# Two value fills moved into the first two attention units, key heads two units later, and smaller changes beside it

### What is the reference?

```python
# attention: 32 query heads, 8 key/value heads of 128, window of 128 keys, DIM 512
q, k, v = x @ wq, x @ wk, x @ wv                 # by head
q, k = rope(q, pos), rope(k, pos)
scores = einsum('bqhgd,bshd->bhgqs', q, k) * HEAD_DIM ** -0.5
scores = where((j <= i) & (j > i - 128), scores, finfo.min)
attn = softmax(scores)
x = layernorm(x + einsum('bhgqs,bshd->bqhgd', attn, v) @ wo)
# FFN, hidden 1376, every linear with a rank-16 adapter: x @ w.T + 2 * (x @ a.T) @ b.T
x = layernorm(x + lora(silu(lora(x, w1)) * lora(x, w3), w2))
```

### What was edited?

The second pair of value heads is projected in units 0 and 1 (before: 2 and 4), and key heads 2 and 3 in units 2 and 3 (before: 0 and 1); the chunks of weights follow that order. The last weight split ahead of unit 0 is moved behind the first row maximum on VectorE, and ahead of unit 0's exponentials on ScalarE. The halo mask, in every first block of a head, is a float addition (0 or the lowest float) in place of a predicated copy. The reciprocals of the row sums go to unused columns of the scores' PSUM banks. FFN chunks use ten raw slots: five more lie over the rotated queries and keys, and are first filled once the scores that read those are done.

```diff
@@ -51,13 +51,13 @@
 
 BANK = 512
 WIDE = 1024
-RAW_SLOTS, SPLIT_SLOTS = 5, 9
+RAW_SLOTS, FFN_RAW_SLOTS, SPLIT_SLOTS = 5, 10, 9
 
 Q_FILLS = Q_HEADS // 2
 V_CHUNKS = KV_HEADS // 2
 LEAD = 3
-KEYS_AT = [-1, -1, 0, 1, 5, 7, 10, 13]
-VALUES_AT = [(-1, -1), (2, 4), (8, 9), (12, 13)]
+KEYS_AT = [-1, -1, 2, 3, 5, 7, 10, 13]
+VALUES_AT = [(-1, -1), (0, 1), (8, 9), (12, 13)]
 OUTS_AT = [3, 4, 5, 6, 7, 9, 10, 11, 12, 13, 14, 14, 15]
 OUT_PARTS = Q_HEADS // 2
 PAIRED = 4
@@ -125,7 +125,7 @@
 
 
 SPLIT_LIMITS = {-1: 6, 0: 2, 1: 2, 2: 2, UNITS - 1: 1}
-AFTER_FILL = [0, 1, 0, 1, 1, 1, 1]
+AFTER_FILL = [0, 1, 0, 1, 1, 1, 0]
 
 
 def last_up(n):
@@ -162,6 +162,29 @@
 
 
 SPLITS, STEP_SPLITS = splits_by_period()
+FIRST_SPLITS = SPLITS[-1][1 + sum(AFTER_FILL):]
+FIRST_FFN = CHUNK_NO[FFN_CHUNKS[0]]
+NEW_RAW_SLOTS = FFN_RAW_SLOTS - RAW_SLOTS
+RAW_AT_NEW = [RAW_SLOTS + n for n in (2, 3, 0, 4, 1)]
+SCORES_BEFORE = dict(zip(RAW_AT_NEW, [3 * BLOCKS, 6 * BLOCKS, 7 * BLOCKS, UNITS, UNITS]))
+
+
+def raw_place(c):
+
+    if c < FIRST_FFN:
+        return c % RAW_SLOTS
+    n = (c - FIRST_FFN) % FFN_RAW_SLOTS
+    return c % RAW_SLOTS if c < FIRST_FFN + RAW_SLOTS else RAW_AT_NEW[n - RAW_SLOTS] if n >= RAW_SLOTS else (FIRST_FFN + n) % RAW_SLOTS
+
+
+RAW_AT = [raw_place(c) for c in range(len(CHUNKS))]
+RAW_USE = [RAW_AT[:c + 1].count(RAW_AT[c]) for c in range(len(CHUNKS))]
+
+
+def raw_before(c):
+
+    earlier = [p for p in range(c) if RAW_AT[p] == RAW_AT[c]]
+    return CHUNKS[earlier[-1]] if earlier else None
 
 
 def attention_and_ffn(nc, x_rows, x_cols, weights, rope, outside, merging, ident, out):
@@ -185,12 +208,14 @@
         w_hi = sb(ctx, "w_hi", [P, SPLIT_SLOTS, WIDE], f32r)
         w_lo = sb(ctx, "w_lo", [P, SPLIT_SLOTS, WIDE], f32r)
         id_sb = sb(ctx, "id_sb", [P, P])
-        outside_sb = sb(ctx, "outside_sb", [P, SUBS, P], i32)
+        outside_sb = sb(ctx, "outside_sb", [P, SUBS, P])
         merging_sb = sb(ctx, "merging_sb", [P, PAIR, SUB], i32)
-        none_before = sb(ctx, "none_before", [P, P])
         cos_sin = sb(ctx, "cos_sin", [P, 2, SEEN])
 
 
+        ffn_raw_ctx = ExitStack()
+        w_raw_more = sb(ffn_raw_ctx, "w_raw_more", [P, NEW_RAW_SLOTS, WIDE])
+        ffn_raw_ctx.close()
         q_rot = sb(ctx, "q_rot", [P, 2, BLOCKS * SUBS, GROUP, SUB])
         k_rot = sb(ctx, "k_rot", [P, KV_HEADS, SEEN])
         v_hi = sb(ctx, "v_hi", [P, SEEN_BLOCKS, KV_HEADS * HEAD], f32r)
@@ -199,7 +224,6 @@
         by_cos = sb(ctx, "by_cos", [P, 2, BANK])
         neg_max = sb(ctx, "neg_max", [P, SUBS])
         sums = sb(ctx, "sums", [P, SUBS])
-        inv_sums = sb(ctx, "inv_sums", [P, SUBS])
         probs = sb(ctx, "probs", [P, SUBS, P])
         pt_hi = sb(ctx, "pt_hi", [P, GROUP, P])
         pt_lo = sb(ctx, "pt_lo", [P, GROUP, P])
@@ -254,11 +278,12 @@
         tile_banks = [ps_proj[0][:, :], ps_proj[1][:, :], ps_scores[:, 0:BANK], ps_scores[:, BANK:2 * BANK]]
         ps_turn, ps_low, ps_g, ps_low2 = ps_o, ps_pt, ps_pt, ps_o
         scores = ps_scores[:, :].rearrange("p (a c) -> p a c", a=SUBS // PAIR)
+        inv_sums = ps_scores[:, BANK - SUBS:BANK]
         pt_by_head = ps_pt[:, :].rearrange("p (s h q) -> p h s q", s=SUBS, h=GROUP)
 
 
         x_loaded = [sem(f"x_loaded{k}") for k in range(KD)]
-        w_loaded = [sem(f"w_loaded{r}") for r in range(RAW_SLOTS)]
+        w_loaded = [sem(f"w_loaded{r}") for r in range(FFN_RAW_SLOTS)]
         rows_loaded, rope_loaded, rules_loaded, ident_loaded = sem("rows_loaded"), sem("rope_loaded"), sem("rules_loaded"), sem("ident_loaded")
         const_set, ones_set, stored = sem("const_set"), sem("ones_set"), sem("stored")
 
@@ -289,8 +314,10 @@
         def split_slot(chunk):
             return CHUNK_NO[chunk] % SPLIT_SLOTS
 
-        def raw_slot(chunk):
-            return CHUNK_NO[chunk] % RAW_SLOTS
+        def raw_of(chunk, cols):
+
+            r = RAW_AT[CHUNK_NO[chunk]]
+            return w_raw[:, r, cols] if r < RAW_SLOTS else w_raw_more[:, r - RAW_SLOTS, cols]
 
         def plain_no(chunk):
 
@@ -350,14 +377,16 @@
         def _(sp):
             def load_w(c):
 
-                if c >= RAW_SLOTS:
-                    before = CHUNKS[c - RAW_SLOTS]
-                    if before in STACKED:
-                        sp.wait_ge(stack_split, stacked_no(before) + 1)
-                    else:
-                        sp.wait_ge(w_split, plain_no(before) + 1)
+                before = raw_before(c)
+                if before is None:
+                    if c >= FIRST_FFN:
+                        sp.wait_ge(scores_done, SCORES_BEFORE[RAW_AT[c]])
+                elif before in STACKED:
+                    sp.wait_ge(stack_split, stacked_no(before) + 1)
+                else:
+                    sp.wait_ge(w_split, plain_no(before) + 1)
                 wide = WIDTH[CHUNKS[c][0]]
-                sp.dma_start(w_raw[:, c % RAW_SLOTS, 0:wide], weights[c, :, 0:wide]).then_inc(w_loaded[c % RAW_SLOTS], 16)
+                sp.dma_start(raw_of(CHUNKS[c], slice(0, wide)), weights[c, :, 0:wide]).then_inc(w_loaded[RAW_AT[c]], 16)
 
             for k in range(KD):
                 sp.dma_start(x_raw[:, k, :], x_cols[k, :, :]).then_inc(x_loaded[k], 16)
@@ -694,10 +723,10 @@
 
                 c = CHUNK_NO[chunk]
                 wide = WIDTH[chunk[0]]
-                act.wait_ge(w_loaded[raw_slot(chunk)], 16 * (c // RAW_SLOTS + 1))
+                act.wait_ge(w_loaded[RAW_AT[c]], 16 * RAW_USE[c])
                 if c >= SPLIT_SLOTS:
                     act.wait_ge(*used(CHUNKS[c - SPLIT_SLOTS]))
-                act.activation(w_hi[:, split_slot(chunk), 0:wide], w_raw[:, raw_slot(chunk), 0:wide], ACT.Copy).then_inc(w_hi_done, 1)
+                act.activation(w_hi[:, split_slot(chunk), 0:wide], raw_of(chunk, slice(0, wide)), ACT.Copy).then_inc(w_hi_done, 1)
 
             def drain(fill):
 
@@ -791,6 +820,8 @@
                 drain(fill)
                 for chunk in splits_after(n):
                     split_w(chunk)
+            for chunk in FIRST_SPLITS:
+                split_w(chunk)
             for u in range(UNITS):
                 places = split_places(u)
                 if u:
...
...
@@ -916,14 +947,14 @@
 
             def split_w(chunk):
 
-                c, s, r = CHUNK_NO[chunk], split_slot(chunk), raw_slot(chunk)
+                c, s = CHUNK_NO[chunk], split_slot(chunk)
                 dve.wait_ge(w_hi_done, c + 1)
                 if chunk in STACKED:
                     second = slice(SECTION, 2 * SECTION)
                     cols = slice(0, WIDTH[chunk[0]])
-                    low(w_hi[second, s, cols], w_raw[second, r, cols], w_hi[second, s, cols].bitcast(f32), stack_split)
+                    low(w_hi[second, s, cols], raw_of(chunk, cols)[second, :], w_hi[second, s, cols].bitcast(f32), stack_split)
                     return
-                raw, hi = w_raw[:, r, 0:WIDTH[chunk[0]]], w_hi[:, s, 0:WIDTH[chunk[0]]]
+                raw, hi = raw_of(chunk, slice(0, WIDTH[chunk[0]])), w_hi[:, s, 0:WIDTH[chunk[0]]]
                 if chunk[0] == "lora_a":
                     raw, hi = (v.rearrange("p (k c) -> p k c", k=KD)[:, :, WHOLE:P] for v in (raw, hi))
                     low(hi, raw, hi.bitcast(f32), w_split)
@@ -974,19 +1005,17 @@
                 dve.wait_ge(row_merged, u + 1)
                 if b == 0:
 
-                    dve.wait_ge(const_set, 2)
-                    dve.copy_predicated(all_rows, outside_sb[:, :, :].rearrange("p (a b) c -> p a b c", b=PAIR),
-                                        none_before[:, :].unsqueeze(1).unsqueeze(1).broadcast_to([P, SUBS // PAIR, PAIR, P])
-                                        ).then_inc(halo_masked, 1)
+                    dve.tensor_tensor(all_rows, all_rows, outside_sb[:, :, :].rearrange("p (a b) c -> p a b c", b=PAIR),
+                                      ALU.add).then_inc(halo_masked, 1)
                     dve.wait_ge(halo_masked, u // BLOCKS + 1)
                 dve.tensor_reduce(neg_max[:, :].rearrange("p (a b) -> p a b", b=PAIR), all_rows, AX.X, ALU.max,
                                   negate=True).then_inc(max_done, 1)
 
             def normalise(u):
                 dve.wait_ge(exp_done, u + 1)
-                dve.reciprocal(inv_sums[:, :], sums[:, :]).then_inc(inv_done, 1)
+                dve.reciprocal(inv_sums, sums[:, :]).then_inc(inv_done, 1)
                 dve.wait_ge(inv_done, u + 1)
-                dve.tensor_tensor(probs[:, :, :], probs[:, :, :], inv_sums[:, :].unsqueeze(2).broadcast_to([P, SUBS, P]),
+                dve.tensor_tensor(probs[:, :, :], probs[:, :, :], inv_sums.unsqueeze(2).broadcast_to([P, SUBS, P]),
                                   ALU.mult).then_inc(probs_done, 1)
 
             def split_pt(u):
@@ -1066,7 +1095,6 @@
                     low(g_lo[:, i % G_SLOTS, :], gate[:, i % 2, :], g_hi[:, i % G_SLOTS, :].bitcast(f32), g_split)
 
             dve.memset(ones[:, :], 1.0).then_inc(ones_set, 1)
```

(10 more changed lines are left out.)

### What did one profiled run look like?

One profiled execution on the slowest core, in us unless ns is written; L12 is line 12 of the kernel. 1 busy time (PEld: TensorE's weight loads), 2 busy tenths in 40 slices (PEclk: granted clock), 3 DMA queues, 4 the chain that ended last, 5 costly groups with the idle time before them and its releaser, 6 DMA issues.

```text
span 248.7 us, 4272 instructions; the slowest of 8 cores (246.0 to 248.7 us)
## 1 busy us (share of the span) xinstructions
PE 234.9 (94%) x1524; PEld 210.6 (85%) x1524; DVE 192.0 (77%) x284; ACT 150.5 (61%) x325; POOL 127.4 (51%) x121
## 2 busy tenths in 40 slices
PE   7989969999999999999999999999999999999990
PEld 3979869898999989989989999887768999998960
DVE  2477996988989989979899887949677366687654
ACT  3486585597497396676874947537734346567311
POOL 0039998988769949948798659533300000000001
PEclk9999979999999999999999999999999999999997
DMA  6994642335435635564326410297122048888002
GB/s 164 302 315 144 181 156 88 127 88 165 131 101 163 179 110 170 147 187 132 105 92 191 144 62 4 79 284 237 56 78 70 33 102 229 241 233 282 19 0 84
DMA packets 11973, 35.30 MB, mean 142 GB/s; under 512 B 1456, under 2 KB 1584, under 8 KB 11952
## 3 DMA queue, kind: packets, MB, share of 16 engines
q1 hardware_dynamic: 11952, 35.03, 47.0%
HBM read 34.50 MB, written 0.52 MB: 141 GB/s over the span
## 4 chain that ended last, share of the span: by engine, by line
PE 38%; DVE 26%; issue 12%; ACT 12%; DMA 9%; POOL 1%; SPq 1%; ACTq 0%; DVEq 0%; POOLq 0%
DVE w_lo L911 10%; DMA w_raw<-weights 9%; PE ps_proj L389 4%; PE ps_proj L391 4%; PE ps_proj L390 4%; ACT w_hi L700 4%; ACT probs L735 3%; PE ps_scores L488 3%; PE ps_outs L390 3%; PE ps_outs L391 3%; PE ps_outs L389 3%; PE ps_proj L475 3%; DVE pt_lo L911 2%; DVE o_lo L911 2%; PE ps_pt L498 2%
## 5 line engine op out<-in xcount | busy, mean ns | idle before, releaser
L911 DVE TENSOR_TENSOR w_lo<-w_raw,w_hi 128x1024 fp32r<-128x1024 f32 (+1 forms) x64 | 86.1, 1352 | 11.7 <-ACT w_hi L700 11.4
L700 ACT ACTIVATE w_hi<-w_raw 128x1024 fp32r<-128x1024 f32 (+2 forms) x72 | 64.0, 917 | 9.5 <-DMA w_raw<-weights 9.1
L854 POOL TENSOR_TENSOR swapped<-swapped,cos_sin 128x512 f32<-128x512 f32 (+1 forms) x24 | 31.6, 1316 | 36.7 <-ACT swapped L721 36.7
L735 ACT ACTIVATE probs<-ps_scores,neg_max 128x128 f32<-128x128 f32 x64 | 22.6, 365 | 28.1 <-DVE neg_max L982 28.1
L389 PE MATMUL ps_proj<-x_hi,w_hi 128*128 128x256 f32 (+1 forms) x128 | 38.7, 302 | 0.4 <-DVE w_lo L911 0.4
L391 PE MATMUL ps_proj<-x_hi,w_lo 128*128 128x256 f32 (+1 forms) x128 | 37.0, 289 | 0.0
L390 PE MATMUL ps_proj<-x_lo,w_hi 128*128 128x256 f32 (+1 forms) x128 | 36.9, 289 | 0.0
L888 POOL TENSOR_TENSOR rstd<-var_eps,minus_half 128x1 f32<-128x1 f32 x4 | 2.2, 550 | 63.8 <-DVE var_eps L1020 63.8
L870 POOL TENSOR_TENSOR q_rot<-by_cos,swapped 128x512 f32<-128x512 f32 x16 | 32.0, 1998 | 2.2
L880 POOL TENSOR_SCALAR_AFFINE_SELECT masked<-pt_hi 128x512 fp32r<-128x512 f32 x32 | 26.3, 843 | 12.7 <-ACT pt_hi L742 12.7
L389 PE MATMUL ps_outs<-w_hi,o_hi 128*128 128x512 f32 x64 | 25.7, 402 | 0.0
(11 more groups left out here) (158 smaller groups left out, 581.5 us busy)
## 6 DMA issues: line engine op xcount, KB each, us to landing
w_raw<-weights SPq DMA_DIRECT2D x46, 512.0 KB, 4.2
w_raw<-weights SPq DMA_DIRECT2D x15, 256.0 KB, 5.5
w_raw<-weights SPq DMA_DIRECT2D x11, 320.0 KB, 4.5
x_raw<-x_cols SPq DMA_DIRECT2D x4, 384.0 KB, 5.8
rows<-x_rows SPq DMA_DIRECT2D x1, 512.0 KB, 4.6
out<-rows SPq DMA_DIRECT2D x2, 256.0 KB, 2.2
cos_sin<-rope SPq DMA_DIRECT2D x1, 384.0 KB, 10.4
outside_sb<-outside SPq DMA_DIRECT2D x1, 256.0 KB, 11.1
```

What stands on the lines that cost most here:

```text
L700: act.activation(w_hi[:, split_slot(chunk), 0:wide], w_raw[:, raw_slot(chunk), 0:wide], ACT.Copy).then_inc(w_hi_done, 1)
L735: e = act.activation(place, merged_row, ACT.Exp, bias=neg_max[:, s:s + 1], accum_out=sums[:, s:s + 1])
L854: pool.tensor_tensor(part, part, table, ALU.mult).then_inc(by_sin_done, 1)
L911: dve.tensor_tensor(out_, full, hi, ALU.subtract).then_inc(done, 1)
```

### What were the times without the change?

| | |
|---|---|
| median of 2 runs | 250.19 us (249.59 to 250.79) |
| the profiled execution | 250.37 us, span of its slowest core 248.7 us |
| spans of all cores | 246.0 to 248.7 us |
| mean granted clock of TensorE, by core | 0.987 (slowest core) to 0.996 |
| TensorE busy | 234.9 us (94%) |
| VectorE busy | 192.0 us (77%) |
| ScalarE busy | 150.5 us (61%) |
| GpSimd busy | 127.4 us (51%) |
| normalise, 128x512, 16 times on VectorE | 919 ns each |
| ScalarE's wait for the first FFN weights, up to 165.71 us | 4.40 us |
| TensorE's wait for the normalised rows after it, at 168.73 us | 0.45 us |

### What was expected?

TensorE was taken to bound, VectorE close behind. Going: 2.2 us of wait and about 1.8 of slow clock; coming: 0.9; net 3.1, plus 0.5 for cheaper VectorE work, giving 246.6 us, range 244.3 to 249.8.

### What happened to the run time?

The edit saved 1.2% of the run time.

The changed kernel took 247.17 us (median) against 250.23 us; ratio 0.9884, 95% interval 0.9860 to 0.9909. The profiled execution has spans of 244.4 to 244.8 us on its eight cores, where the kernel before had 246.0 to 248.7. So the kernel is 1.2% faster, and in this execution its cores end together.

A forecast was written before the change was run, and what follows sets the result against it.

The forecast's parts named there:

- The wait and the clock: In unit 0, TensorE's 2.2 us wait for the first normalised rows and about 1.8 us of slow clock would go.
- New waiting of 0.9 us for the value weights: In unit 0's gap, TensorE would newly wait 0.9 us, the value weights' low half being made behind the maximum.
- Which part shortens the chain: In unit 0, the maximum starts about 1.6 us earlier, the mask takes about 0.7 us, rows come about 1.3 us earlier.
- That later units hide the cheaper VectorE work: Across units, PSUM reciprocals and the added mask save VectorE perhaps 0.2 us each, mostly hidden; 0.5 us counted in all.
- Ten raw slots bring nothing: In the FFN, nothing counted: ScalarE's 4.4 us wait for first weights stays; TensorE lost only 0.45 us to it.
- The strongest way to the other side: Units 1 and 2, each 0.7 us less TensorE work: softmax chain exposed, clock falls, 256 us; over 2% slower given 0.05.

### Why was the prediction right, and which of its steps were not?

The prediction was 246.6 us, 3.6 us less than before; measured were 247.17 us beside 250.23, ratio 0.9884, which is 2.9 us. The main cause is the one named: the softmax chain of the first units, exposed to TensorE, became short enough. By the transposes of unit 5, where both kernels have done the same work, TensorE is 3.7 us ahead (median of eight cores, 81.5 to 77.8), and 2.8 us of that are left at its last matmul (240.6 to 237.8). On core 0 the 3.5 us by unit 5 are 2.4 us of waits for normalised rows and 1.6 us for GpSimd's causal masks that are gone, less 0.5 us of new waiting for a weight. That the total came out so near is in part luck: of what the prediction left out, some shortened the time and some lengthened it.

- **The wait and the clock (2.2 and 1.8 us to go): both went, but the clock's share depended on a wait that the prediction had not seen.** In the kernel before TensorE stood still for 2.1 to 2.2 us at 34 us on every core, and five of the eight cores then ran their next transposes and scores at the lower of the two clocks (1.2 instead of 2.4 GHz), 3.2 us from the first start to the last end for what takes 1.7 after: granted clock 0.83 from 30 to 40 us. After the change no core waits there and all are granted 1.00. By the transposes of unit 1 the five were 1.8 to 2.0 us behind the other three. But from unit 0's transposes to those of unit 5 the five took 47.6 to 47.9 us and the three 47.5, 47.5 and 46.8, because the three waited 0.7 to 1.6 us for GpSimd's masks at 50 to 51 us and the five did not. So the lost clock alone was worth 0.1 to 1.1 us, an estimate from these times. Its whole 1.8 us was won because the wait for the masks, which would have taken its place, went too.
- **New waiting of 0.9 us for the value weights: somewhat less, and in another place.** TensorE waits 0.9 us where it waited 0.4, for the low half of the query weights, which are now the first fill of unit 0, and 0.2 us at most behind that: 0.5 to 0.7 us more in all.
- **Which part shortens the chain: mis-sized.** The prediction gave the mask and the reciprocals 0.5 us of their own and the rest to the order of the work. With only the mask and the reciprocals changed, the kernel's ratio was 0.9919 (0.9890 to 0.9947) and TensorE was 2.2 us ahead at unit 5; with only the order and the earlier first maximum it was 0.9924 (0.9876 to 0.9973) and 1.7 us. Both together, with five raw slots and the tensors at their old places, were 0.9851 (0.9821 to 0.9881) and 4.2 us. The parts add up. The cheaper mask (0.70 us for about 0.9 to 1.0) and normalisation (0.69 for 0.92) act in unit 0, where the first wait falls from 2.2 to 1.4 us, and the clock is kept on every core. The wait for GpSimd's causal masks falls from 1.6 us on core 0 to 0.6 with them alone; with the order and the first maximum alone it does not occur, and neither does it in the changed kernel.
- **That later units hide the cheaper VectorE work: right on two cores of eight.** The ten units from 5 to 15 took 91.5 us on these two before, and 92.2 to 92.9 on the other six, where TensorE waited 0.4 to 0.9 us for normalised rows at 109 us and in part at 168. With the mask and the reciprocals alone no core waits there and all take 91.5 to 91.6 us. The prediction's 0.5 us for all units stands for up to 0.9 us of waits in the later units alone, and for 2.2 us by unit 5.
- **Ten raw slots bring nothing: wrong as the kernel stands.** The prediction looked at the 4.4 us wait of ScalarE for the first FFN weights, which stays as it said (3.8 us on the slowest core), and not at the later ones. With five slots in the changed kernel ScalarE waited 6.2 us for weights in the FFN on the slowest core, and TensorE 2.3 us for the gate's low half behind it; the slowest span was 248.0 us, against 244.8 and 245.1 us with ten. Four other cores waited 0.9 to 1.0 us; with ten slots none waits. Timed, the changed kernel's ratio was 0.9870 (0.9841 to 0.9899) and that of five slots 0.9912 (0.9881 to 0.9944), overlapping and from different occasions; the median span of a core was 244.7 and 246.0 us. With the tensors at their old places five slots took 246.45 us and ten 246.37, so there nothing shows in the time, though two cores still waited 1.1 and 1.6 us. Why the slots are worth less there stays open.
- **A cost that the prediction lacked: the places of the operands in SBUF.** The change drops a constant of 512 bytes and the reciprocals' 16 bytes a partition, and all tensors behind them move. Matmuls over 256 columns then take 281 ns for 277. With two unused tensors put in the gaps they are back at 278 ns, and the last stretch (from unit 15's transposes to the last matmul) takes 66.7 us on every core, against 67.8 us on every core without them. From unit 0's transposes to the last matmul the places cost 1.6 us (203.3 to 204.9 us, medians). This hid the gain of the slots and of the later units. The timed kernel's ratio at the old places was 0.9807 (0.9745 to 0.9870), against 0.9884 (0.9860 to 0.9909) without them; the intervals just overlap, but the median span of a core was 243.4 us for 244.6.
- **The strongest way to the other side** (units 1 and 2 exposed, the clock lost again) did not come: no wait for normalised rows shows on any core of the profiled execution, and the clock is 1.00. In a second one a single core waited 0.6 us for them, in the last units. It was near. With the reciprocals back in SBUF TensorE waited 1.1 to 1.3 us for the rows, still at the full clock.

Why a reciprocal in PSUM makes a 128x512 multiplication 0.2 to 0.3 us shorter: with both inputs in SBUF it took 0.69 us at its best and 0.92 to 1.00 us on average, and with one input in PSUM 0.69 us on average in every run. In the kernel before the six of sixteen that began while GpSimd ran an operation with two SBUF inputs took 1.27 to 1.31 us, and the others 0.69; with one input in PSUM they took 0.69 us beside the same GpSimd operations. The Trainium skill, page "SBUF — State Buffer", section "SBUF: two separate sides", says that a VectorE operation with two SBUF inputs and a GpSimd operation that reads SBUF lock a common pair of ports against each other, for a whole instruction. The traces agree for the normalisation beside these operations, by the times just given. GpSimd's own masks of the low half fell too, from 792 to 663 ns on core 0, but not by the reciprocals: with these back in SBUF they took 661 to 665 ns on all cores. It is the halo mask, a predicated copy with two SBUF inputs before, that they ran beside. What the mask alone gives in time was not told apart; the reciprocals alone give 1.0 us at unit 5 (78.8 against 77.8).

### What carries over to other kernels?

When an engine stands close behind the bottleneck, look for the units in which its chain is exposed (here some of the first, and on six of eight cores one or two later) and sum every saving on that chain there, on GpSimd too. Compute the gain for each core, and compare the cores stage by stage: here a lost clock on five cores hid a wait that the other three had, so that removing either alone would have won little, by the estimate above. After a change that adds or removes a tensor, compare the mean time of one matmul of the same form; if it moved, keep the old places with an unused tensor and measure again.

### What did the runs show of the hardware that was not expected?

- Moving the operands by some hundred bytes changed the time of a matmul: in the large groups without a wait ahead, 256 columns took 277 to 279 ns at one set of places and 280 to 283 at the other, on all eight cores; 384 columns did not get slower (336 to 339 ns in the runs at the full clock, and 336 to 337). Which operand, and which of the two shifts, wasn't tried.
- A wait of 2.2 us cost the full clock on five cores of one execution and one of 2.1 to 2.2 us did not on the other three. With 1.4 us in one piece, or with several waits of 1.2 us and less, the granted clock of that stretch stayed at 1.00 on all eight cores.
- With operands at the old places and ten slots the last 66.7 us of TensorE's work agreed within 0.1 us over eight cores in two kernels; with five slots they differed by up to 3 us (2 at the old places). The cores that took longer are those that waited for late weights.
